# Conv and mixture-of-experts kernel on 8 cores: first gates loaded one tile at a time, high parts on GpSimd, warm-up products in array halves

## Chip, cores and metric

One Trainium2 chip, all 8 of its cores, each with 4 of the 32 images. The metric is the device time of the slowest core in microseconds (us). Before the change it is 476.76 us, the median of 3 runs (475.79 to 476.93).

## What is computed

Two layers on x of 32x64x56x56 floats. The first is a 3x3 convolution with fake quantization: the weights are made ternary, the activations are rounded by a scale of each channel that comes from the maximum over **all** 32 images. The second is a residual mixture of experts on the normalized result.

```
qw  = clip(round(w / ws), -1, 1) * ws             # ws = mean |w|
qx  = round(x * 127 / amax) * amax / 127          # amax: per channel, over all images
y   = conv3x3(qx, qw) + bias
t   = group_norm(y, 32 groups) * scale + bias     # one token of 64 channels for each pixel
top2 of t @ Wg, softmax over the two -> gates     # 8 experts
ye  = (silu(t @ w1[e] + b1[e]) * (t @ w3[e] + b3[e])) @ w2[e] + b2[e]
out = y + sum_e gates[e] * ye[e] + the same form with shared weights, without a gate
```

## The kernel before, in words

**Layout.** An image lies on 128 partitions: even rows of the 64 channels on one half, odd rows on the other, 1568 elements each. It is worked in four tiles of 392. A step is one tile by one expert; expert 0 is the shared one. Image 0 begins with its four shared steps (k = 0 to 3), then come 32 routed steps, in tile order; 36 steps for each image.

**Start.** Every core reads all 32 images once for the maxima (`maxima`, SyncE's queue into `amring`, VectorE reduces). The last reduction lets a chain of small VectorE operations go (`am` to `xs`), then `quant(0, 0)`, a reciprocal, `quant(0, 1)`, `cw_high(0)` (the first conv weights) and so on; ScalarE rounds (`x_round`). TensorE meanwhile multiplies constants: `keep_warm(WARM_LOAD)` when all but a few maxima are read, `keep_warm(WARM_CHAIN)` after the last; 17 products of 128 columns each. `conv_first` waits for the first weights and the first rounded rows.

**Tokens.** fp32 products are made from two fp32r parts. For tile t of image 0, `first_apply(t)` (VectorE) writes the normalized tile to `xn`, `t_high(0, .., t, a)` (ScalarE) writes the rounded high part into `tok`, for the two halves a, and `t_low(0, 0, t, a)` (VectorE) subtracts the two into the low part. `up_g` of step k < 4 waits for tile k's parts. With EARLY_TOKENS = 2 the parts of tiles 0 and 1 are made ahead of the steps; those of tiles 2 and 3 follow in each engine's stream behind step 0 and step 1 (ScalarE: behind `silu(p, k)`, VectorE: behind `hidden(p, k)`). So VectorE makes them behind the hidden product of steps 0 and 1.

**Gates of image 0.** After step 3 TensorE multiplies all tokens by the router (`route`), ScalarE and VectorE find the top two (`top2`, `gates`), and SyncE stores the table to DRAM (`store_gates`) and reads it back, each row broadcast to 64 partitions, into `gb`, a view of `amring` (`load_gates`, two transfers of 784 KB for each tile). Tiles 0 and 1 are loaded one behind the other without a wait; tile 2 follows when tile 0's mixes are done (`gates_free`), and takes its place. The mixes (`mix` on VectorE, `gate` and `add` on GpSimd) multiply an expert's output by its gate and add it; they are in fixed places of each engine's in-order stream, in image 0 from step 17 on, four mixes to three steps, so that the backlog is made good by the image's end. TensorE goes on with `up` and `down` products; the hidden product (`hidden`, VectorE) stands behind the mixes in VectorE's stream.

**After it.** `conv(2, ..)` follows the last step of image 0; from there on the images run alike.

Of the kernel before, what the change touches and what calls it, by code (L numbers as in the profile page):

```python
# [33 lines left out]
TILES = 4  # L34
# [48 lines left out]

EARLY_TOKENS = 2

# [8 lines left out]
H_RING = RUN + 1  # L94
WARM_LOAD, WARM_CHAIN = 17, 17
GATE, UP = 0, 1
# [123 lines left out]
def xn_parts(n, tiles):  # L220

    return tiles if n == 0 else TILES + NH * (n - 1) + -(-tiles * NH // TILES)


# [5 lines left out]
def conv_moe(nc, x, wT, w13, w2, wg, cb, gns, gnb, b13, b2, group, ident, fold, rev, out):  # L230
    ctx = ExitStack()
    with ctx:
# [157 lines left out]
        xn_done = sem("xn_done")  # L390
        th_done = sem("th_done")
        tl_done = sem("tl_done")
        sq_done = sem("sq_done")
# [80 lines left out]
        def _(sp):  # L474
# [66 lines left out]
            def body(p, par, prep, ahead):  # L541
                if p == 0:
                    store_gates(0, 0)
                    sp.wait_ge(gates_out, 16)
                    load_gates(0, 0, 0)
                    load_gates(0, 0, 1)
                gates_free(p, 0)
# [30 lines left out]
        def _(pool):  # L578
# [42 lines left out]
            def affine(n):  # L621

                pool.wait_ge(rstd_done, n + 1)
                pool.wait_ge(th_done, tok_parts(n - 1, TILES, 1))
                pool.wait_ge(xn_done, xn_parts(n - 1, TILES))
# [6 lines left out]
            pool.wait_ge(consts, N_CONST)  # L632
            std(0)
            std(1)
            affine(1)
# [53 lines left out]
        def _(act):  # L689
# [163 lines left out]
            def body(p, par, prep, ahead):  # L853
# [9 lines left out]
                for k in range(STEPS):  # L863
                    silu(p, k)
                    if p == 0 and k + EARLY_TOKENS < TILES:
                        for a in range(2):
                            t_high(0, par, k + EARLY_TOKENS, a)
                    if p == 0 and k == FIRST_ROUTE:
# [33 lines left out]
        def _(dve):  # L902
# [110 lines left out]
            link0_n[0] += 1  # L1013
            quant(0, 1)
            dve.wait_ge(link0, link0_n[0])
            cw_high(0)
            shift(0)
            cw_low(0)
# [32 lines left out]
            def t_low(n, par, j, a):  # L1051

                tiles = TILES // NH if n else 1
                part, half = slice(j * tiles * TN, (j + 1) * tiles * TN), slice(a * C, (a + 1) * C)

                dve.wait_ge(xn_done, xn_parts(n, (j + 1) * tiles))
                dve.wait_ge(th_done, tok_parts(n, (j + 1) * tiles, a))
                dve.tensor_tensor(tok[par][a][(1 - a) * C:(2 - a) * C, part], xn[half, part],  # L1058
                                  tok[par][a][half, part].bitcast(F32), ALU.subtract).then_inc(tl_done, 1)
# [57 lines left out]
            first_affine()  # L1117
            first_apply(0)
            for a in range(2):
                t_low(0, 0, 0, a)  # L1120
            for t in range(1, TILES):
                first_apply(t)
            for t in range(1, EARLY_TOKENS):
                for a in range(2):
                    t_low(0, 0, t, a)
# [64 lines left out]
            def body(p, par, prep, ahead):  # L1190
# [11 lines left out]
                for k in range(STEPS):  # L1202
                    hidden(p, k)
                    for q, j in downs(p, k):
                        if direct(q, j) and place_of(j) < 2:
                            mix(q, q % 2, j)
                    if p == 0 and k + EARLY_TOKENS < TILES:
                        for a in range(2):
                            t_low(0, par, k + EARLY_TOKENS, a)
# [33 lines left out]
        def _(pe):  # L1243
# [68 lines left out]
            def route(n, par):  # L1312

                aux_free(n, "route")

                pe.wait_ge(th_done, tok_parts(n, TILES, 1))
                pe.wait_ge(tl_done, tok_parts(n, TILES, 1))
# [30 lines left out]
            pe.matmul(aux(0, "weights")[:, 0:1], half_sb[:], wsum[:], start=True, stop=True).then_inc(aux_done, 1)  # L1348

            def keep_warm(times):  # L1350

# [6 lines left out]
            keep_warm(WARM_LOAD)  # L1358
            pe.wait_ge(am_read, AM_READS)
            keep_warm(WARM_CHAIN)  # L1360

# [27 lines left out]
            def up_g(p, k, par, conv_before):  # L1389
                if p == 0 and k < TILES:  # L1390

                    pe.wait_ge(th_done, tok_parts(0, k + 1, 1))
                    pe.wait_ge(tl_done, tok_parts(0, k + 1, 1))
# [141 lines left out]
```

## Time and profile before

| | |
|---|---|
| median of 3 runs | 476.76 us |
| the profiled execution, device time | 476.8 us |
| its slowest core (core 2), first to last instruction | 474.9 us |
| spans of its cores | 470.2 to 474.9 us |
| TensorE busy on core 2 | 379.7 us, 80% |
| VectorE, ScalarE, GpSimd busy | 338.4 (71%), 249.2 (52%), 238.0 us (50%) |
| 16 DMA engines, bytes moved | 61.50 MB |

The profile has a page of the slowest core and a trace of every core. A busy time counts an instruction from its start to its modelled end. A view of waits names the instruction that waited and the one that ended the wait; the figures behind it are the sum, the number of waits and the longest. "Issue" of a DMA is the time when SyncE starts it, "to landing" runs from there to the last byte.

### The profile page before, as it was taken

What the parts mean: (1) busy time and instruction counts of PE and PEld (TensorE: products, weight loads), DVE (VectorE), ACT (ScalarE), POOL (GpSimd) and SP (SyncE); (2) the same over time, 40 slices, a digit from 0 to 9 for tenths busy, and PEclk for the clock granted to TensorE, in tenths of its full rate; (3) what the DMA queues carried; (4) which work ended last, traced back from release to release, by engine and by line L of the source; (5) the groups of instructions that cost most, each with busy time, mean ns of one, the idle gap of its engine ahead of it and who ended that gap; (6) DMA issues with size and microseconds to landing.
All of it is one profiled execution on the core that took longest, in us unless ns stands there. A gap on an engine that the chain in (4) does not pass through costs nothing.

```text
span 474.9 us, 9092 instructions; the slowest of 8 cores (470.2 to 474.9 us)
## 1 busy us (share of the span) xinstructions
PE 379.7 (80%) x2102; PEld 300.2 (63%) x2102; DVE 338.4 (71%) x505; ACT 249.2 (52%) x426; POOL 238.0 (50%) x256
## 2 busy tenths in 40 slices
PE   0000000998999799999999999999999999999994
PEld 0000000997867488688877886987787678688682
DVE  1567867937679569966878688377776887666665
ACT  0001000268698577646886565378756555666562
POOL 6002420050010488898367686523876684477673
PEclk9999999999999899999999999999999999999999
DMA  7899999650003909634906090085062307606610
GB/s 203 288 334 298 337 327 330 210 137 1 2 1 77 203 2 217 142 102 97 203 1 148 8 220 18 1 179 121 1 154 68 86 20 161 136 19 137 135 37 17
DMA packets 12849, 61.50 MB, mean 130 GB/s; under 512 B 2816, under 2 KB 5504, under 8 KB 10624
## 3 DMA queue, kind: packets, MB, share of 16 engines
q1 hardware_dynamic: 10992, 59.01, 46.7%
q10 hardware_dynamic: 1808, 1.93, 1.6%
q8 instruction: 20, 0.33, 0.3%
q14 instruction: 29, 0.24, 0.2%
HBM read 54.91 MB, written 3.61 MB: 123 GB/s over the span
## 4 chain that ended last, share of the span: by engine, by line
PE 70%; DMA 17%; DVE 6%; issue 3%; ACT 2%; POOL 1%; POOLq 0%; DVEq 0%; SPq 0%; ACTq 0%
PE slot L1385 41%; DMA amring<-in_x 14%; PE slot L1432 10%; PE ye L1432 9%; PE slot L1248 7%; DVE amall L917 3%; DMA amring<-gates_d 2%; PE ye L1320 1%; DVE h L1137 1%; DVE amall L948 1%; ACT s L836 1%; PE ye L1330 1%; PE ye L1340 1%; POOL pprod L647 0%; ACT yes L849 0%
## 5 line engine op out<-in xcount | busy, mean ns | idle before, releaser
L836 ACT ACTIVATE s<-slot,b_sb 128x392 f32<-128x392 f32 (+1 forms) x252 | 148.1, 631 | 67.2 <-PE slot L1385 53.5
L1137 DVE SCALAR_TENSOR_TENSOR h<-slot,b_sb,s 128x392 f32<-128x392 f32 (+1 forms) x203 | 130.6, 679 | 53.2 <-ACT s L836 47.7
L1385 PE MATMUL slot<-toka,mw 128*128 128x392 f32 x576 | 155.3, 351 | 3.8 <-DVE tokb L1058 1.9
L1385 PE MATMUL slot<-tokb,mw 128*128 128x392 f32 x576 | 150.6, 342 | 0.0
L1385 PEld LDWEIGHTS slot<-toka,mw 128*128 128x128 f32 x576 | 101.8, 188 | 27.2 <-issue 26.5
L1385 PEld LDWEIGHTS slot<-tokb,mw 128*128 128x128 f32 x576 | 104.6, 188 | 2.4 <-issue 2.1
L647 POOL TENSOR_TENSOR pprod<-yes,amring 128x392 f32<-128x392 f32 x51 | 58.2, 1140 | 71.5 <-ACT yes L849 50.6
L661 POOL TENSOR_TENSOR acc<-acc,pprod 128x392 f32<-128x392 f32 x62 | 66.5, 1073 | 13.2 <-POOL pprod L647 13.2
L661 POOL TENSOR_TENSOR acc<-acc,prod 128x392 f32<-128x392 f32 x62 | 65.1, 1050 | 9.9 <-DVE prod L1166 1.3
L917 DVE TENSOR_REDUCE amall<-amring 128x1 f32<-128x1568 f32 x28 | 50.0, 1786 | 21.2 <-DMA amring<-in_x 20.9
L1432 PE MATMUL slot<-h,w_sb 128*64 128x392 f32 x232 | 47.1, 516 | 2.6 <-DVE h L1137 2.5
L1432 PE MATMUL ye<-h,w_sb 128*64 128x392 f32 x232 | 45.0, 498 | 0.0
L849 ACT ACTIVATE yes<-slot,b_sb 128x392 f32<-128x392 f32 x56 | 32.6, 587 | 17.7 <-PE slot L1432 15.8
L1353 PE MATMUL ye<-half_sb 128*128 128x128 f32 x68 | 9.9, 319 | 38.7 <-DVE amall L917 38.7
L1137 DVE SCALAR_TENSOR_TENSOR mstage<-slot,b_sb,s 128x392 f32<-128x392 f32 (+1 forms) x49 | 31.5, 679 | 12.1 <-ACT s L836 11.6
L1348 PE MATMUL ye<-wsum,half_sb 128*128 128x1 f32 x2 | 0.6, 349 | 43.6 <-DVE wsum L928 43.6
L1163 DVE SCALAR_TENSOR_TENSOR prod<-ye,b_sb,amring 128x392 f32<-128x392 f32 x48 | 28.9, 622 | 7.8 <-PE ye L1432 7.1
L1353 PEld LDWEIGHTS ye<-half_sb 128*128 128x128 f32 x68 | 9.7, 234 | 38.8 <-issue 38.8
L1432 PEld LDWEIGHTS ye<-h,w_sb 128*64 128x64 f32 x232 | 17.2, 139 | 22.1 <-issue 22.1
L775 ACT ACTIVATE q_own<-qtmp,magic_sb 128x784 fp32r<-128x784 f32 x6 | 5.6, 947 | 47.5 <-DVE qtmp L979 47.5
L1348 PEld LDWEIGHTS ye<-wsum,half_sb 128*128 128x128 f32 x2 | 0.5, 314 | 43.5 <-issue 43.5
L1432 PEld LDWEIGHTS slot<-h,w_sb 128*64 128x64 f32 x232 | 14.5, 137 | 21.1 <-issue 20.9
(120 smaller groups left out, 364.2 us busy)
## 6 DMA issues: line engine op xcount, KB each, us to landing
amring<-gates_d SPq DMA_DIRECT2D x32, 784.0 KB, 10.1
amring<-in_x SPq DMA_DIRECT2D x29, 784.0 KB, 8.1
out<-acc SPq DMA_DIRECT2D x16, 196.0 KB, 10.2
xin<-in_x SPq DMA_DIRECT2D x3, 784.0 KB, 7.6
q_oth<-q_own SPq DMA_DIRECT2D x6, 391.5 KB, 8.8
amring<-in_x SPq DMA_DIRECT2D x3, 392.0 KB, 7.4
mstage<-in_w ACTq DMA_DIRECT2D x1, 1152.0 KB, 7.1
amring<-in_x SPq DMA_DIRECT2D x2, 196.0 KB, 7.4
```

The source lines that it names most:

```text
L647: pool.tensor_tensor(pprod[:], ye_sb[k % YE_RING][:], gb[t % 2][:, e - 1, :], ALU.mult).then_inc(mixed_p, 1)
L661: pool.tensor_tensor(acc[t][:], acc[t][:], product(p, k)[:], ALU.add).then_inc(acc_done, 1)
L775: act.activation(q_own[n % 2][:, rows, 1:1 + W], rounded_from(n)[:].rearrange("p (j w) -> p j w", w=W)[:, rows], ACT.Identity, bias=magic_ ...
L836: act.activation(s_sb[k % 2][:, a], g_slot(k)[:, a, 0:TN], ACT.Silu, bias=b13_sb[:, expert_of(k), 0:1]).then_inc(s_done, 1 if halves(k) el ...
L849: act.activation(ye_sb[k % YE_RING][:], down_bank(k)[:, 0:TN], ACT.Identity, bias=b2_sb[:, expert_of(k):expert_of(k) + 1]).then_inc(ye_rea ...
L917: dve.tensor_reduce(amall[:, 0, i * AM_RING + j + 1:i * AM_RING + j + 2], amring[:, j, :], AX.X, ALU.max, apply_absolute_value=True).then_ ...
L1137: dve.scalar_tensor_tensor(h_ring(p, k)[:, a], u_slot(k)[:, a, 0:TN], b13_sb[:, expert_of(k), 1:2], s_sb[k % 2][:, a], ALU.add, ALU.mult). ...
L1163: dve.scalar_tensor_tensor(out, down_bank(k)[:, 0:TN], b2_sb[:, e:e + 1], other, ALU.add, op).then_inc(mixed_v, 1)
L1248: ins = pe.matmul(conv_out[t], cw[:, k, hl, dx].rearrange("p a c -> p (a c)"), (q_own, q_oth)[k][n % 2][:, t * TR:(t + 1) * TR, dx:dx + W] ...
L1353: pe.matmul(ye[0][:, 0:P], half_sb[:], half_sb[:], start=True, stop=True)
L1385: ins = pe.matmul(out[:, a, 0:TN], mw[:, expert_of(k), w, part, :], tok[par][a][:, tokens(k)], start=(part == HIGH), stop=(part == LOW))
L1432: ins = pe.matmul(down_bank(k)[a * C:(a + 1) * C, 0:TN], w2_sb[:, expert_of(k), :], h_ring(p, k)[:, a, :], start=True, stop=True)
```

## The change

- `load_gates(0, 0, 1)` on SyncE waits until the two transfers of tile 0 have landed.
- The high parts of tiles 2 and 3 of image 0 are made by GpSimd (`t_high`, one tensor_scalar for each tile and half), behind `std(0)` and ahead of `std(1)`, with a semaphore of their own, `th_first`. ScalarE's four activations for them are gone. Those who waited for `th_done` of these tiles wait for `th_first`.
- EARLY_TOKENS is 3: VectorE makes xn and low parts tile by tile, tiles 0 to 2 ahead of step 0's hidden product, tile 3 behind it.
- `cw_high(0)` stands ahead of `quant(0, 1)` on VectorE.
- The warm-up behind the last maximum is no longer 17 products of 128 columns but 4 products of 392 columns in row halves of the array, 4 of 196 columns in quarters, and 6 of the old kind.

```diff
-EARLY_TOKENS = 2
+EARLY_TOKENS = 3
+HIGH_ON_POOL = 2
-WARM_LOAD, WARM_CHAIN = 17, 17
+WARM_LOAD, WARM_CHAIN = 17, 6
+def th_parts(n):
+    return tok_parts(n, TILES, 1) - 2 * (TILES - HIGH_ON_POOL)
...
@@ block.sync, body @@
                     load_gates(0, 0, 0)
+                    sp.wait_ge(gb_in[0], 32)
                     load_gates(0, 0, 1)
...
@@ block.gpsimd @@
             std(0)
+            def t_high(t, a):
+                part, half = slice(t * TN, (t + 1) * TN), slice(a * C, (a + 1) * C)
+                pool.tensor_scalar(tok[0][a][half, part], x1[0][half, part], gain[half, 0:1], shift_sb[half, 0:1],
+                                   ALU.mult, ALU.add).then_inc(th_first, 1)
+            pool.wait_ge(affine_done, 1)
+            pool.wait_ge(conv_read, TILES)
+            for t in range(HIGH_ON_POOL, TILES):
+                for a in range(2):
+                    t_high(t, a)
             std(1)
...
@@ block.scalar, body @@
                     silu(p, k)
-                    if p == 0 and k + EARLY_TOKENS < TILES:
-                        for a in range(2):
-                            t_high(0, par, k + EARLY_TOKENS, a)
...
@@ block.vector @@
-            quant(0, 1)
             dve.wait_ge(link0, link0_n[0])
             cw_high(0)
+            quant(0, 1)
             shift(0)
...
             first_affine()
-            first_apply(0)
-            for a in range(2):
-                t_low(0, 0, 0, a)
-            for t in range(1, TILES):
+            for t in range(EARLY_TOKENS):
                 first_apply(t)
-            for t in range(1, EARLY_TOKENS):
                 for a in range(2):
                     t_low(0, 0, t, a)
...
                     if p == 0 and k + EARLY_TOKENS < TILES:
+                        first_apply(k + EARLY_TOKENS)
                         for a in range(2):
                             t_low(0, par, k + EARLY_TOKENS, a)
...
@@ block.tensor @@
+            warm = wstage[:].rearrange("p a b c -> p (a b c)")
+            def warm_by_rows(pairs):
+                for _ in range(pairs):
+                    for a in range(2):
+                        pe.matmul(ye[a][:, 0:TN], half_sb[a * C:(a + 1) * C, :], warm[a * C:(a + 1) * C, 0:TN],
+                                  start=True, stop=True)
+            def warm_by_quarters(n):
+                for m in range(2):
+                    for a in range(2):
+                        pe.matmul(ye[a][m * C:(m + 1) * C, 0:n], half_sb[a * C:(a + 1) * C, 0:C],
+                                  warm[a * C:(a + 1) * C, 0:n], start=True, stop=True)
...
             keep_warm(WARM_LOAD)
             pe.wait_ge(am_read, AM_READS)
+            warm_by_rows(2)
+            warm_by_quarters(TN // 2)
             keep_warm(WARM_CHAIN)
```

## Rows read from the trace of the kernel before

**Rows 1.** View of the cores: span of each and mean granted TensorE clock.

```profile
core 0: 471.8 us, clock 0.997
...
core 2: 474.9 us, clock 0.994
...
core 5: 472.9 us, clock 0.999
```

**Rows 2.** Waits, core 2, 88 to 215 us: sum, times, longest.

```profile
DVE prod L1166 <- DMA amring<-gates_d: 3.0, 1, 3.0
...
PE slot L1432 <- DVE h L1137: 2.5, 1, 2.5
```

**Rows 3.** Core 2, one stretch: length, busy PE, PEld, DVE, ACT, POOL; clock; DMA.

```profile
162.00:166.00 4.00, 3.95 (x14) 1.88 (x16) 2.72 (x4) 1.17 (x2) 3.51 (x4) 0.57 0.93 198
```

**Rows 4.** Core 2: first router products; conv of image 2 (ns min/median/max, starts).

```profile
L1320 PE MATMUL ye<-toka,wg_r x4: 338/340/345, 120.3 to 121.4; 128*128 128x392 f32 x4
...
L1248 PE MATMUL slot<-q_own,cw x24: 342/348/453, 205.6 to 213.3; 128*128 128x392 f32 x24
```

**Rows 5.** The same two lines on core 0, and its wait for the gates.

```profile
L1320 PE MATMUL ye<-toka,wg_r x4: 338/340/345, 119.9 to 120.9; 128*128 128x392 f32 x4
...
L1248 PE MATMUL slot<-q_own,cw x24: 342/347/451, 202.1 to 209.8; 128*128 128x392 f32 x24
...
DVE prod L1166 <- DMA amring<-gates_d: 1.3, 1, 1.3
```

**Rows 6.** The same on core 5.

```profile
L1320 PE MATMUL ye<-toka,wg_r x4: 337/340/345, 120.3 to 121.4; 128*128 128x392 f32 x4
...
L1248 PE MATMUL slot<-q_own,cw x24: 342/348/451, 203.2 to 210.9; 128*128 128x392 f32 x24
...
DVE prod L1166 <- DMA amring<-gates_d: 2.3, 1, 2.3
```

**Rows 7.** Gate loads on SyncE, core 2: tile 0, image 0, with its transfers' landing.

```profile
L520 SPq DMA_DIRECT2D amring<-gates_d x2: 467/528/590, 148.4 to 148.9; - x2
...
DMA to landing us min/median/max: 7.7/9.7/11.7
```

**Rows 8.** The same, core 2: landing of a pair loaded alone at 250.9 and 251.4.

```profile
DMA to landing us min/median/max: 7.3/8.9/10.6
```

**Rows 9.** Timeline, core 2, token phase: start, us, instruction [idle before <- what ended it].

```profile
110.33 1.27 DVE L1048 TENSOR_SCALAR xn<-x,gain,shift_sb 128x392 f32<-128x392 f32 x3
...
111.35 0.71 ACT L746 ACTIVATE tokb<-x,shift_sb,gain 64x392 fp32r<-64x392 f32 x1
...
111.59 0.52 PE L1385 MATMUL slot<-toka,mw 128*128 128x392 f32 x2
...
112.23 0.56 DVE L1058 TENSOR_TENSOR tokb<-xn,tokb 64x392 fp32r<-64x392 f32 x1
...
113.73 1.16 DVE L1137 SCALAR_TENSOR_TENSOR h<-slot,b_sb,s 128x392 f32<-128x392 f32 x2 [0.94 <-ACT s L836]
...
118.76 0.60 PE L1385 MATMUL slot<-toka,mw 128*128 128x392 f32 x2 [0.76 <-DVE tokb L1058]
...
130.17 0.55 POOL L619 TENSOR_TENSOR rstd<-gvar,mhalf_sb 128x1 f32<-128x1 f32 x1 [23.00 <-ACT gvar L722]
```

**Rows 10.** GpSimd by line, core 2, up to 130 us: busy, mean ns.

```profile
L605 POOL TENSOR_SCALAR wq<-wq,ws 128x576 f32<-128x576 f32 x1 | 2.2, 2216 | 0.2 <-POOL wq L603 0.2
...
L601 POOL TENSOR_SCALAR wq<-wstage,rws 128x576 f32<-128x576 f32 x1 | 0.7, 740 | 14.7 <-DVE rws L934 14.7
```

**Rows 11.** Timeline, core 2, start of the convolution and a run of down products.

```profile
91.88 1.80 ACT L775 ACTIVATE q_own<-qtmp,magic_sb 128x784 fp32r<-128x784 f32 x2 [47.48 <-DVE qtmp L979]
...
93.16 4.68 PE L1248 MATMUL slot<-q_own,cw 128*128 128x392 f32 x24 [0.42 <-DVE cw L996]
...
122.52 1.49 PE L1432 MATMUL ye<-h,w_sb 128*64 128x392 f32 x8
```

**Rows 12.** Timeline, core 1: the 17 warm-up products behind the last maximum.

```profile
88.20 4.03 PE L1353 MATMUL ye<-half_sb 128*128 128x128 f32 x34 [0.25 <-DVE amall L948]
```

More of the change, by code:

```diff
@@ L391, in conv_moe @@
         th_done = sem("th_done")
+        th_first = sem("th_first")
         tl_done = sem("tl_done")
@@ L623, in affine @@
                 pool.wait_ge(rstd_done, n + 1)
-                pool.wait_ge(th_done, tok_parts(n - 1, TILES, 1))
+                pool.wait_ge(th_done, th_parts(n - 1))
+                pool.wait_ge(th_first, 2 * (TILES - HIGH_ON_POOL))
                 pool.wait_ge(xn_done, xn_parts(n - 1, TILES))
@@ L1056, in t_low @@
                 dve.wait_ge(xn_done, xn_parts(n, (j + 1) * tiles))
-                dve.wait_ge(th_done, tok_parts(n, (j + 1) * tiles, a))
+                if n:
+                    dve.wait_ge(th_done, tok_parts(n, (j + 1) * tiles, a) - 2 * (TILES - HIGH_ON_POOL))
+                elif j < HIGH_ON_POOL:
+                    dve.wait_ge(th_done, tok_parts(0, j + 1, a))
+                else:
+                    dve.wait_ge(th_first, 2 * (j - HIGH_ON_POOL) + a + 1)
                 dve.tensor_tensor(tok[par][a][(1 - a) * C:(2 - a) * C, part], xn[half, part],
@@ L1314, in route @@
                 aux_free(n, "route")
-                pe.wait_ge(th_done, tok_parts(n, TILES, 1))
+                pe.wait_ge(th_done, th_parts(n))
+                pe.wait_ge(th_first, 2 * (TILES - HIGH_ON_POOL))
                 pe.wait_ge(tl_done, tok_parts(n, TILES, 1))
@@ L1390, in up_g @@
                 if p == 0 and k < TILES:
-                    pe.wait_ge(th_done, tok_parts(0, k + 1, 1))
+                    if k < HIGH_ON_POOL:
+                        pe.wait_ge(th_done, tok_parts(0, k + 1, 1))
+                    else:
+                        pe.wait_ge(th_first, 2 * (k - HIGH_ON_POOL) + 2)
                     pe.wait_ge(tl_done, tok_parts(0, k + 1, 1))
```

## Prediction

> **What bounds the kernel now.** I read the view of the cores first, since the metric is the slowest. Core 2 takes 474.9 us, core 0 471.8 and core 5 472.9 [rows 1]; all have the same program, so something costs core 2 about 3 us that core 0 does not pay. The waits of core 2 between the last maximum and the conv of image 2 name it: VectorE stood 3.0 us at its first mix, for the gates that come back from DRAM, and TensorE then 2.5 us for the hidden product that stands behind this mix in VectorE's stream [rows 2]. Right after this idle time the granted clock is 0.57 of full speed over 162 to 166 us, that is, TensorE ran at 1.2 GHz instead of 2.4 for most of it [rows 3]: (1 - 0.57) x 4 = 1.7 us of work lost.
>
> To see what of this reaches the end I cut each core's span in four: start to the first conv product (C), C to the first router product (R), R to the conv of image 2, and from there to the end. On core 2 C is 93.16 [rows 11], R 120.3, conv of image 2 at 205.6 [rows 4]. So R to conv 2 takes 85.3 us, and the rest 474.9 - 205.6 = 269.3. On core 0 the same two are 202.1 - 119.9 = 82.2 and 471.8 - 202.1 = 269.7, with a wait for the gates of 1.3 us [rows 1, 5]; on core 5 203.2 - 120.3 = 82.9 and 269.7, with 2.3 us [rows 1, 6]. The last part is alike everywhere, hence what is gained before conv 2 is gained at the end. The third part is 82.2 at a wait of 1.3, 82.9 at 2.3, and 85.3 at 3.0 with the clock's fall. The step from 2.3 to 3.0 us of wait costs 2.4 us, 1.7 of it the clock.
>
> **The change, part by part.**
>
> *Gates of tile 1 behind tile 0.* The second transfer of tile 0 was issued at 148.9 and landed 11.7 us later, at 160.6, with tile 1's two transfers behind it on the same 16 engines [rows 7]. A pair loaded alone landed 10.6 us after its second issue [rows 8]. That pair shared its time with a store of 196 KB, and here nothing else moves, so the gain lies between 1.1 us and about 2; I take 1.5. Core 2's wait goes from 3.0 to 1.5 us, core 5's to 0.8, core 0's to none. Core 0 shows that a wait of 1.3 leaves the third part at 82.2, and TensorE's idle time in it is then short enough that no fall of the clock follows. Even at the low end, a wait of 1.9, core 2 would be between cores 0 and 5 (82.2 to 82.9). For core 2 the third part goes from 85.3 to 82.1: 3.2 us. Below a wait of 1.3 no row shows the third part. From 2.3 to 1.3 it shrinks by 0.7 only, so it flattens; I count no further gain (bounds: 0 and the 1.3 us themselves). Core 5 gains 0.8, core 0 nothing or 0.1. The price of the new wait: on SyncE tile 1's load, then the wait for tile 2's place, are queued behind it. Tile 1 is then issued near 159 and lands by the same 10.6 us near 170. Its first user is the mix of step 12, behind the eight mixes of tile 0. Four mixes go to three steps, so these are six steps, and a step of the third part takes 82.2 / 32 = 2.6 us on average: some 15 us after the gates' arrival, or 174. Tile 1 costs nothing; were that cover gone, it would be paid one for one on both engines.
>
> *High parts by GpSimd, tokens tile by tile.* TensorE idles 0.76 us before step 3 at 118.76, for the last low part, and before step 2 in the same way [rows 9]. The low parts wait for ScalarE's high parts, 0.71 us each, of which four stand between the silus of steps 0 to 2. These four go away: 2.8 us of ScalarE, which is not what ends last here. GpSimd has nothing to do in the 23 us up to 130.17 [rows 9], from 107.2 on, so its four lie beside other work. Their price there: a tensor_scalar of the same form (L601: two operands, multiply then add) takes 0.74 us for 576 elements, another form 2.22 us [rows 10]; for 392 elements that is 0.50 or 1.51 us. I take 0.5, the same form: four of them, from 107.9 on, end near 110.1, ahead of the 113.2 at which VectorE wants the first. On VectorE xn of tile 1 to 3 costs 1.27 / 3 = 0.42 us each and a low part 0.56 [rows 9]. In the new order: tile 0 as now (its low parts end at 110.3, where xn 1 to 3 begin), xn 1 and the low parts of tile 1, bounded by ScalarE's high part that ends at 112.06, to 112.8 as now; then xn 2 and two low parts, 0.42 + 1.12 and the gaps, to about 114.4. The hidden product of step 0 started at 113.73 and takes 1.16 [rows 9]; now it runs 114.5 to 115.7. Then xn 3 and its low parts to 117.3, the hidden product of step 1 to 118.5, against 117.3 now. So what is late next is not the tokens but these hidden products: step 3 of TensorE can start at 118.0 instead of 118.76, and its second half, which comes 0.45 us behind the first, at 118.6 instead of 119.2. The router, right behind step 3, starts 0.6 us earlier (0.2 to 1.0). All cores gain this, as R moves and the gate path with it.
>
> The low part's 0.56 us is with GpSimd idle. What they take beside a GpSimd operation, this stage does not show. If each of tile 0's two low parts is held up by a whole operation of 0.5 us, they end at 111.3, and TensorE, whose step 0 begins at 111.59 [rows 9], still finds them; so up to there the cost is nothing.
> The Trainium skill (SBUF — State Buffer, "Who interferes with whom") speaks against this part: a VectorE instruction with two inputs in SBUF and a GpSimd instruction that reads SBUF take an exclusive port pair, and the second one waits for the whole of the first. By it the low parts of tile 0 would be the ones held up, and the sum stays the same as long as a GpSimd operation is short; it is the rival below when it is long.
>
> *Conv weights ahead of rows.* The first conv product at 93.16 was released by the weights; the first rounded half image ends about 0.95 us after 91.88, near 92.8, so it is late next, and with the same 0.25 us from release to start TensorE begins at 93.1 [rows 11]. The second half is quantized 0.6 us later and rounded by 94.05, and TensorE wants it after 6 products, at 94.2. I count 0.05 us (0 to 0.15).
>
> *Warm-up products.* 17 products now take 4.03 us, 0.23 each [rows 12]; 6 take 1.4. A product of 392 columns in column halves takes 8 instructions in 1.49 us for 4 products, so 0.37 us each with two side by side, and 0.7 alone [rows 11]. Row halves do not occur in the trace. If they overlap like column halves, 4 of them take 1.4 us, and 4 quarters of 196 columns 0.4 to 0.7; if nothing overlaps, 2.8 and 1.4. The whole is 3.2 to 5.6 us against 4.03, or from -0.8 to +1.6 us on TensorE. I take 3.3, as the row nearest is that of column halves. On core 2 the old ones ended 0.42 us ahead of 93.16 [rows 11], so they began near 88.7; the new ones end at 92.0, 1.1 us ahead of the conv: nothing gained, nothing lost. The long end ends at 94.3 and delays the conv by 1.2 us.
> The Trainium skill (TensorEngine Tiling (Array Packing), "Key Properties") lets tiles run in parallel but has a change of tiling mode drain the array; by it three changes would be paid here, which the 1.1 us ahead of the conv can hold.
>
> **Sum.** C 93.1, plus 27.15 - 0.6 = 26.55 to R, plus 82.1, plus 269.3 gives 471.1 for core 2; for core 5, which starts its conv like core 2, 93.1 + 26.55 + 82.1 + 269.7 = 471.4, and this is then the slowest. Against 474.9 that is -3.5 us. The profiled execution took 476.8, 1.9 more than its slowest core; 471.4 + 1.9 = 473.3, and as its time is within 0.1 of the median, I forecast 473.3 for the median too.
>
> **The rivals.**
> *A. The clock falls in the convolution.* Half the array's work and 1 us of idle stand ahead of it. Against it: core 5 waited 2.3 us for its gates and its mean clock stayed at 0.999, core 2's is 0.994 [rows 1, 6]. For it: no row shows what array halves count for. Price, by the fall that is there: 1.7 us [rows 3] on the slowest core: 475.0.
> *B. Row halves do not overlap.* 1.2 us: 474.5.
> *C. The first gates come no sooner*, since transfers already run in order and tile 1's barely disturb tile 0's: then the clock's fall stays, only 0.65 us are gained: 476.15. Against it: 10.6 for a pair alone against 11.7.
> *D. GpSimd holds up VectorE*, the slower side. If a high part takes 1.5 us, as the slower form would, and the two engines really exclude each other, then they alternate: low parts of tile 0 end at 112.1, those of tile 1 at 116.3, of tile 3 at 120.7, the hidden product of step 1 at 121.9 instead of 118.5. R comes 3.4 us later than forecast, and TensorE, which would end step 0 near 114.0, idles 2.3 us before step 1, nearly the 2.5 us after which core 2's clock fell [rows 2]: 1.7 more. 473.3 + 3.4 + 1.7 = 478.4, slower than before; without the fall 476.7. It decides from about 1.2 us for a high part on. Against it: the row of the same form has 0.5.
>
> **How the numbers follow.** Forecast 0.60, A 0.13, B 0.10, C 0.09, D 0.05, and 0.03 for a larger gain (a third part below 82.1 as GpSimd starts its mixes sooner). The range of the forecast itself, from its terms (tokens 0.2 to 1.0, third part 80.8 to 82.6, conv start), is 471.6 to 474.1. To leave out no more than 2 in 10 it must take in A and B: 471.4 to 475.3. A difference of 0.3%, 1.4 us, is about what can be told from no change: faster, below 475.3, holds the forecast, A, B and the larger gain less a little, 0.82; C and half of D are the same, 0.13; slower 0.05.
>
> **What would show each step.** Gates: tile 0's second transfer lands 10 to 10.6 us after its issue; VectorE's wait for them on core 2 is near 1.5 us; the clock stays at full speed there on every core; spans of the cores lie within 1.5 us of each other but for their start; no mix waits for tile 1. Tokens: GpSimd's four operations take about 0.5 us each; TensorE waits before steps 2 and 3 for hidden products, not for low parts; R minus C is 26.5. Warm-up: it ends near 92.0 and the granted clock stays full in the conv. The prediction is wrong if the third part stays above 83 with a wait under 2 us, if R minus C is not below 27, or if the convolution starts after 93.3 by its own fault.

## The result, and the profile after

Over seven runs of each kernel in turn on one chip, the changed kernel took 474.93 us (474.30 to 475.66), the kernel before 476.76: a ratio of 0.9961, with a 95% interval of 0.9947 to 0.9975. The change makes the kernel faster by 1.8 us. The forecast was 473.3, a gain of 3.5: the direction was right, the size twice what came, and the time lies in the stated range (471.4 to 475.3) but above the range of the forecast case itself (to 474.1). Now and then an execution of any of these kernels is some per cent longer, with a lower clock on the cores of a die; such executions are left out of the numbers here and below.

The profiled execution took 474.3 us; it is the fastest of the seven. The view of the cores, which answers to [rows 1]:

```profile
core 3: 472.7 us, clock 0.998
...
core 5: 472.1 us, clock 0.997
```

The core that stood out at 474.9 us is gone, and no mean clock is below 0.996. The slowest is now core 3, and in this execution the odd cores (472.1 to 472.7) are all longer than the even ones (469.9 to 471.2); that comes back below. Waits of core 3 between 88 and 215 us (engine, what stood still, what it waited for: sum, times, longest), which answer to [rows 2]:

```profile
DVE prod L1187 <- DMA amring<-gates_d: 2.0, 1, 2.0
...
PE slot L1426 <- ACT yes L872: 1.6, 1, 1.6
PE slot L1476 <- DVE h L1158: 1.5, 1, 1.5
```

The wait for the gates fell from 3.0 to 2.0 us, not to the 1.5 of the forecast, and TensorE's wait behind it from 2.5 to 1.5. The stretch of [rows 3] on core 3 (length; busy PE, PEld, DVE, ACT, POOL; granted clock; DMA), and the two cuts of the span that answer to [rows 4]:

```profile
162.00:166.00 4.00, 4.00 (x25) 2.92 (x21) 2.31 (x4) 3.27 (x6) 3.71 (x4) 1.00 0.95 232
```

```profile
L1343 PE MATMUL ye<-toka,wg_r x4: 342/342/344, 120.0 to 121.1; 128*128 128x392 f32 x4
...
L1270 PE MATMUL slot<-q_own,cw x24: 342/347/456, 203.0 to 210.6; 128*128 128x392 f32 x24
```

The granted clock there is 1.00 where it was 0.57, and TensorE runs 25 instructions in the 4 us instead of 14. R to the conv of image 2 (the prediction's third part) takes 203.0 - 120.0 = 83.0 us. The same on core 0, which answers to [rows 5], first the load of tile 0's gates with its landing:

```profile
L528 SPq DMA_DIRECT2D amring<-gates_d x2: 467/534/601, 148.1 to 148.6; - x2
...
DMA to landing us min/median/max: 6.1/7.7/9.3
```

```profile
L1343 PE MATMUL ye<-toka,wg_r x4: 337/340/345, 119.9 to 121.0; 128*128 128x392 f32 x4
...
L1270 PE MATMUL slot<-q_own,cw x24: 342/348/453, 201.5 to 209.1; 128*128 128x392 f32 x24
...
DVE prod L1187 <- DMA amring<-gates_d: 0.6, 1, 0.6
```

Here the second transfer lands 9.3 us after its issue, and the third part is 81.6. On core 3 it is issued 0.1 us later, as R is, and lands after 10.7, which answers to [rows 7]:

```profile
L528 SPq DMA_DIRECT2D amring<-gates_d x2: 468/522/576, 148.2 to 148.7; - x2
...
DMA to landing us min/median/max: 7.5/9.1/10.7
```

Cores 0 to 7, third part against VectorE's wait for the gates: 81.6 and 0.6; 82.0 and 1.6; 81.8 and 0.8; 83.0 and 2.0; 81.4 and 0.6; 82.5 and 1.7; 81.7 and 0.8; 82.9 and 2.0. So with the clock full a microsecond of wait still costs about one. The part behind conv 2 is 269.6 to 269.9 everywhere; before it was 269.7 to 269.8 on six cores and 269.3 on the two where the clock had fallen (2 and 6).

The token phase on core 3, timeline (start, duration, engine, line, instruction, idle time before it and what ended that), which answers to [rows 9]:

```profile
108.04 0.88 POOL L649 TENSOR_SCALAR toka<-x,gain,shift_sb 64x392 fp32r<-64x392 f32 x1 [0.83 <-DVE shift_sb L1057]
...
109.02 1.06 POOL L649 TENSOR_SCALAR tokb<-x,gain,shift_sb 64x392 fp32r<-64x392 f32 x1
109.05 0.56 DVE L1083 TENSOR_TENSOR toka<-xn,toka 64x392 fp32r<-64x392 f32 x1 [0.58 <-ACT toka L769]
...
109.78 0.70 DVE L1083 TENSOR_TENSOR tokb<-xn,tokb 64x392 fp32r<-64x392 f32 x1 [0.18 <-ACT tokb L769]
...
111.63 0.52 PE L1426 MATMUL slot<-toka,mw 128*128 128x392 f32 x2
...
112.24 0.56 DVE L1083 TENSOR_TENSOR tokb<-xn,tokb 64x392 fp32r<-64x392 f32 x1
...
112.84 0.48 DVE L1068 TENSOR_SCALAR xn<-x,gain,shift_sb 128x392 f32<-128x392 f32 x1
...
114.68 1.16 DVE L1158 SCALAR_TENSOR_TENSOR h<-slot,b_sb,s 128x392 f32<-128x392 f32 x2
...
115.45 0.60 PE L1426 MATMUL slot<-toka,mw 128*128 128x392 f32 x2 [0.21 <-DVE h L1158]
...
117.59 2.23 DVE L1158 SCALAR_TENSOR_TENSOR h<-slot,b_sb,s 128x392 f32<-128x392 f32 x4
...
118.36 0.60 PE L1426 MATMUL slot<-toka,mw 128*128 128x392 f32 x2 [1.07 <-DVE h L1158]
...
120.05 0.34 PE L1343 MATMUL ye<-toka,wg_r 128*128 128x392 f32 x1
```

TensorE now waits for hidden products (L1158) before steps 2 and 3, no longer for low parts. From step 0 to the router it takes 120.05 - 111.63 = 8.42 us; before it was 8.7 [rows 4, 9]. And TensorE ahead of the router, which answers to [rows 11, 12]:

```profile
88.71 1.59 PE L1379 MATMUL ye<-wstage,half_sb 64*128 64x392 f32 x8 [1.02 <-DVE amall L968]
90.23 0.56 PE L1386 MATMUL ye<-wstage,half_sb 64*64 64x196 f32 x8
90.72 1.60 PE L1392 MATMUL ye<-half_sb 128*128 128x128 f32 x12
93.00 4.89 PE L1270 MATMUL slot<-q_own,cw 128*128 128x392 f32 x24 [0.67 <-ACT q_own L798]
```

The warm-up ends at 92.32, 3.6 us after its start, and the first conv product now waits 0.67 us for the rounded rows instead of the weights. No pause shows where the products change from halves to quarters and back to the whole array: each group starts just before the modelled end of the one ahead.

### The profile page after: what moved, and what is told of

Its sections match the earlier page's. It is cut to its first block, busy times and chain, and to the rows that moved or that the text cites. A ratio compares the mean times of both kernels' runs of the same rounds, so it can differ in the third digit from the quotient of the medians.

```text
span 472.7 us, 9086 instructions; the slowest of 8 cores (469.9 to 472.7 us)
## 1 busy us (share of the span) xinstructions
PE 378.1 (80%) x2096; PEld 297.0 (63%) x2096; DVE 336.3 (71%) x505; ACT 246.5 (52%) x422; POOL 242.5 (51%) x260
## 4 chain that ended last, share of the span: by engine, by line
PE 72%; DMA 17%; DVE 5%; issue 3%; ACT 1%; SPq 0%; POOLq 0%; DVEq 0%; POOL 0%; ACTq 0%
PE slot L1426 42%; DMA amring<-in_x 15%; PE slot L1476 10%; PE ye L1476 9%; PE slot L1270 7%; DVE amall L937 3%; DMA amring<-gates_d 2%; PE ye L1343 1%; PE ye L1353 1%; DVE h L1158 1%; PE ye L1363 1%; DMA gates_d<-gT 0%; DVE amall L968 0%; ACT s L859 0%; ACT tokb L769 0%
## 5 line engine op out<-in xcount | busy, mean ns | idle before, releaser
L1158 DVE SCALAR_TENSOR_TENSOR h<-slot,b_sb,s 128x392 f32<-128x392 f32 (+1 forms) x203 | 130.5, 680 | 53.9 <-ACT s L859 48.4
L1476 PE MATMUL slot<-h,w_sb 128*64 128x392 f32 x232 | 45.9, 505 | 1.5 <-DVE h L1158 1.5
L872 ACT ACTIVATE yes<-slot,b_sb 128x392 f32<-128x392 f32 x56 | 32.5, 587 | 16.1 <-PE slot L1476 14.2
L1158 DVE SCALAR_TENSOR_TENSOR mstage<-slot,b_sb,s 128x392 f32<-128x392 f32 (+1 forms) x49 | 31.5, 679 | 11.8 <-ACT s L859 11.6
L1392 PE MATMUL ye<-half_sb 128*128 128x128 f32 x46 | 7.2, 326 | 37.5 <-DVE amall L937 37.5
L1392 PEld LDWEIGHTS ye<-half_sb 128*128 128x128 f32 x46 | 6.8, 238 | 37.9 <-issue 37.9
## 6 DMA issues: line engine op xcount, KB each, us to landing
amring<-gates_d SPq DMA_DIRECT2D x32, 784.0 KB, 10.7
```

The costliest lines, as they stand in the source:

```text
L872: act.activation(ye_sb[k % YE_RING][:], down_bank(k)[:, 0:TN], ACT.Identity, bias=b2_sb[:, expert_of(k):expert_of(k) + 1]).then_inc(ye_rea ...
L1158: dve.scalar_tensor_tensor(h_ring(p, k)[:, a], u_slot(k)[:, a, 0:TN], b13_sb[:, expert_of(k), 1:2], s_sb[k % 2][:, a], ALU.add, ALU.mult). ...
L1392: pe.matmul(ye[0][:, 0:P], half_sb[:], half_sb[:], start=True, stop=True)
L1476: ins = pe.matmul(down_bank(k)[a * C:(a + 1) * C, 0:TN], w2_sb[:, expert_of(k), :], h_ring(p, k)[:, a, :], start=True, stop=True)
```

## The experiments

Experiments 1, 2, 3 and 7 ran on one chip, 4, 5, 6 and 8 on a second, 9, 10 and 11 on a third, each group with its own runs of the kernel before. The median of that differed from chip to chip (476.76 us in the section on the result, 474.7 to 475.0 here), so each result is given as its ratio to the kernel before on its own chip, with a 95% interval.

**1. The change without the order of the loads.**

```
             sp.wait_ge(gates_out, 16)
             load_gates(0, 0, 0)
-            sp.wait_ge(gb_in[0], 32)
             load_gates(0, 0, 1)
```

> The changed kernel with tile 1's gates loaded right behind tile 0's again, without the wait. In the changed kernel the worst core waited 2.0 us for the gates, with tile 0's second transfer landing 10.7 us after its issue, and its third part (first router product to the conv of image 2) was 83.0 us. Theory: the order of the loads is worth about 1 us of landing on the slow cores (11.7 instead of 10.7) and nearly all of the gain. Then here the landing is 10 to 11.7 us, the worst core waits 3 us, its third part is 85 with the clock fallen, and the time is 476.5, the kernel before less 0.3. Rival: the landing depends on the other cores and not on tile 1's transfers. Then it is 9.3 to 10.7 here too, and the time stays at 474.9.

Measured 0.9996 (0.9985 to 1.0008): the gain is gone with this one line. On core 0 the waits (same columns as above) and the stretch where the clock falls:

```profile
DVE prod L1185 <- DMA amring<-gates_d: 2.8, 1, 2.8
...
PE slot L1474 <- DVE h L1156: 2.4, 1, 2.4
```

```profile
161.00:165.00 4.00, 4.00 (x15) 1.72 (x14) 1.97 (x3) 1.76 (x4) 3.71 (x4) 0.58 0.77 158
```

Its third part is 85.4 us, as on core 2 before, and cores 4 and 7 stand at 85.4 and 84.8 with waits of 2.8 and 2.5; the cores with waits of 1.0 to 1.3 stand at 81.9 to 82.1. Core 2 is the exception: with the same wait of 2.8 and nearly the same idle time of TensorE its clock stays full, and its third part is 83.6:

```profile
PE slot L1474 <- DVE h L1156: 2.3, 1, 2.3
```

```profile
161.00:165.00 4.00, 4.00 (x24) 2.79 (x21) 2.31 (x3) 3.38 (x6) 3.71 (x4) 1.00 0.75 155
```

Without the order of the loads nothing of the gain is left that can be told from zero.

**2. That wait alone, in the kernel before.** The same line added, nothing else.

> The kernel before with the one wait on SyncE ahead of tile 1's gates, nothing else. Theory: nearly all of the gain: the landing is 9.3 to 10.7 us, third parts 81.4 to 83.0, no fall of the clock behind the gates; time 475.1, that is 1.6 to 1.8 under the kernel before. Rival (the other parts matter as forecast, 0.65 us): 475.6.

Measured 0.9983 (0.9968 to 0.9997). Core 3, waits:

```profile
DVE prod L1168 <- DMA amring<-gates_d: 1.9, 1, 1.9
...
PE slot L1387 <- DVE tokb L1060: 1.9, 2, 1.1
```

Landings fall into two groups, 9.3 to 9.6 us after the second issue and 10.5 to 10.9, as in the changed kernel. The third part is at most 83.0, and no core shows the fall. The old wait for the low part (tokb) is there. The gain is 0.8 us (0.1 to 1.5), half of what was expected, but its interval and the whole change's overlap (0.9968 to 0.9997 against 0.9947 to 0.9975). Behind R the two kernels do not differ: the longest third part is 83.0 in both and the last part 269.6 to 269.8 here. What the rest of the change adds can therefore only lie ahead of R.

**3. The tokens alone.** The changed kernel without the order of the loads, with the conv weights behind the rows and the 17 old warm-up products.

> The kernel before with the token part alone: high parts of tiles 2 and 3 by GpSimd, tokens tile by tile, three tiles ahead of step 0. Order of the conv weights, warm-up products and gate loads as before. Theory from the trace of the changed kernel: VectorE's hidden products, 1 us later each, take back most of the forecast 0.6 us: start of step 0 to the router 8.42 us instead of 8.69, first conv product to the router 26.85 us instead of 27.1, time 476.5. Rival (step 0 of TensorE itself was delayed by GpSimd beside VectorE): conv to step 0 grows from 18.4 to 18.6, and the router stays at 27.05.

Measured 0.9988 (0.9974 to 1.0002). Core 2, first conv product and first router products:

```profile
92.80 4.68 PE L1268 MATMUL slot<-q_own,cw 128*128 128x392 f32 x24
```

```profile
L1341 PE MATMUL ye<-toka,wg_r x4: 338/340/345, 119.6 to 120.7; 128*128 128x392 f32 x4
```

R - C is 119.6 - 92.8 = 26.8 us, 0.3 less than in the kernel before and in experiment 2 (27.1). (In experiment 1, which has the tokens too, it is 27.05, as the conv weights take 0.2 back; see experiment 4.) The tokens are worth this much, and it cannot be told from nothing in the total, the more so as the gates still cost core 2 a third part of 85.8.

**4. The conv weights ahead of the rows, alone.**

```
-            quant(0, 1)
             dve.wait_ge(link0, link0_n[0])
             cw_high(0)
+            quant(0, 1)
```

> The kernel before with cw_high(0) ahead of quant(0, 1), nothing else. From the last maximum to the first conv product 4.28 us instead of 4.46, but from there to step 0 of TensorE 18.6 instead of 18.4, as the second half of the rows is rounded 0.2 us too late for the seventh product. Net nothing: step 0 starts 22.9 us behind the last maximum as before, time the same as before. Rival (the 18.6 of the changed kernel came from GpSimd's high parts): 18.4 here, and 0.2 us gained.

Measured 0.9997 (0.9982 to 1.0013). Core 6, timeline:

```profile
90.60 0.63 DVE L979 TENSOR_SCALAR qtmp<-xin,xs 128x784 f32<-128x784 f32 x1 [0.18 <-DVE xs L966]
...
92.42 4.88 PE L1248 MATMUL slot<-q_own,cw 128*128 128x392 f32 x24
97.14 4.58 PE L1248 MATMUL slot<-q_oth,cw 128*128 128x392 f32 x24
```

The conv starts 1.82 us after the quantization; with the rows first it is 2.0. But its first half takes 4.88 us instead of 4.68, since the second half of the rows is now the late one. The second half starts 97.14 - 90.60 = 6.54 us behind the quantization, against 6.53 on this core in the kernel before: what is gained at the start is handed back within 24 products. It also makes R - C 0.2 us longer (27.3), as C comes that much earlier.

**5. The old warm-up back.** The changed kernel with `WARM_CHAIN` 17 and no row halves or quarters.

> The changed kernel with the old warm-up behind the last maximum, 17 products of 128 columns. In the changed kernel the new ones took 3.7 us and TensorE then idled 0.66 us. Theory: both end ahead of the conv, and the granted clock stays full either way: no change in any stage. Rival: the old ones (4.03 us) are in the way of a conv that now starts 4.28 us behind the last maximum, and cost up to 0.1 us.

Measured 0.9974 (0.9962 to 0.9986); on other chips the changed kernel with the new one had 0.9961 and 0.9969 (experiment 9). R - C is 27.0 to 27.1, third parts are 81.9 to 83.3. The new warm-up products do nothing that can be measured.

**6. Tile 0's gates in two pieces.** If the remaining wait is the length of the load, the experts that are mixed first should have theirs first.

```
+            def load_part(low, high, arrived):
+                for a in range(2):
+                    sp.dma_start(gb[0][a * C:(a + 1) * C, low:high, :],
+                                 gates_d[0, a, low:high, :].unsqueeze(0).broadcast_to([C, high - low, TN])
+                                 ).then_inc(arrived, 16)
-                    load_gates(0, 0, 0)
+                    load_part(0, 4, gb_first)
+                    load_part(4, E, gb_in[0])
```

The mixes of experts 1 to 4 wait for `gb_first`, all else as before.

> The changed kernel with tile 0's gates of image 0 loaded in two pieces, experts 1 to 4 first, with a semaphore of their own for their mixes, then 5 to 8, then tile 1. The first piece should land 6 to 7 us after its second issue instead of 9.3 to 10.7, ahead of VectorE, so the wait of up to 2.0 us is gone on every core. Theory A (the wait is paid by TensorE): third part 81.4 everywhere instead of up to 83.0, 1.3 us under the changed kernel. Theory B (from the run without any wait, where the third part was 82.2 on every core: GpSimd that starts its mixes sooner gets in VectorE's way): third part 82.2, 0.7 us under the changed kernel.

Measured 0.9921 (0.9906 to 0.9937), 470.69 us against 474.69, a larger gain than either theory said. Core 0: the second transfer of the first piece, the first mixes on GpSimd and VectorE, and the two cuts:

```profile
L544 SPq DMA_DIRECT2D amring<-gates_d x1: 590/590/590, 147.1 to 147.1; - x1
...
DMA to landing us min/median/max: 7.8/7.8/7.8
```

```profile
155.16 1.04 POOL L687 TENSOR_TENSOR pprod<-yes,amring 128x392 f32<-128x392 f32 x1 [13.33 <-DMA amring<-gates_d]
...
155.82 0.79 DVE L1204 TENSOR_TENSOR prod<-yes,amring 128x392 f32<-128x392 f32 x1
```

```profile
L1360 PE MATMUL ye<-toka,wg_r x4: 342/342/344, 118.5 to 119.6; 128*128 128x392 f32 x4
...
L1287 PE MATMUL slot<-q_own,cw x24: 342/348/456, 199.8 to 207.5; 128*128 128x392 f32 x24
```

The piece lands at 154.9, ahead of VectorE's first mix, and VectorE waits for it on no core; GpSimd, with nothing else to do, still does. The third part is 199.8 - 118.5 = 81.3, and 81.0 to 81.3 on all eight cores, where it was 81.4 to 83.0. Part of this is another stall: TensorE's wait near 189 to 192 us for an eviction by ScalarE is 0.9 to 1.0 us on every core here, where it was 1.6 on seven of the eight (experiment 8).

**7. No load of gates ahead of the mixes at all.** SyncE fills the places of tiles 0 and 1 from an input array before it stores the table, and their loads from DRAM go. The outputs of these tiles are mixed with other numbers, at the same cost of computation.

> The changed kernel with the gates of tiles 0 and 1 of image 0 read from an input array before the gate table is stored, so no mix waits for gates; the computed table is stored and not used for these two tiles, whose outputs are therefore mixed with other numbers. It shows the floor of the third part at a wait of zero. Theory: the wait is paid one for one by TensorE (0.9 to 1.6 us of a third part of 81.4 to 83.0), behind it a second stall of 1.6 us at 187 to 193 us remains: third part 81.4 on every core, slowest core 1.5 us under the changed kernel, time 473.4. Rival (the stage takes up what comes earlier, as the forecast had it): third part 82.0, time 474.3.

Measured 0.9945 (0.9927 to 0.9963). Nothing waits for gates, and yet the third part is 82.2 to 82.3 on every core, 1 us more than in experiment 6: the expected 81.4 did not come, the rival's 82.0 nearly. Timeline of core 4:

```profile
141.31 2.38 DVE L1084 TENSOR_TENSOR toka<-xn,toka 64x784 fp32r<-64x784 f32 x1
...
141.83 1.03 POOL L671 TENSOR_TENSOR pprod<-yes,amring 128x392 f32<-128x392 f32 x1
...
143.72 1.69 DVE L1084 TENSOR_TENSOR tokb<-xn,tokb 64x784 fp32r<-64x784 f32 x1
...
146.21 0.60 PE L1427 MATMUL slot<-toka,mw 128*128 128x392 f32 x2 [0.74 <-DVE h L1159]
```

The same two low parts in the changed kernel, core 3, while GpSimd still waits for its gates:

```profile
142.83 1.39 DVE L1083 TENSOR_TENSOR toka<-xn,toka 64x784 fp32r<-64x784 f32 x1
...
144.25 0.97 DVE L1083 TENSOR_TENSOR tokb<-xn,tokb 64x784 fp32r<-64x784 f32 x1
```

GpSimd, let go at once, starts its mixes 13 us earlier, at 141.8, beside VectorE's low parts of image 1. These take 2.38 and 1.69 us instead of 1.39 and 0.97, so VectorE loses 1.7 us, and TensorE waits 0.74 us at 146.2 for a hidden product behind them. In experiment 6 the mixes begin at 155.2, when those low parts are done. The third part is as long as with a wait of 1.3 us before the change [rows 5]. (That GpSimd beside the low parts is the cause rests on these durations; no run held GpSimd back with the gates there, and experiment 6 differs from this one in its loads too.)

**8. ScalarE's late eviction.** On core 3 TensorE also waits 1.6 us near 192 for an eviction (L872). The chain of work that ended last shows there, in order, VectorE's `dl` and ScalarE's eviction, which TensorE's next products wait for:

```profile
191.79 1.01 DVE dl L1113
...
193.02 0.60 ACT yes L872
```

The eviction stands in ScalarE's stream behind the tanh that waits for `dl`. The experiment puts the tanh a step later: `AT_TANH` 31 to 32, for all images.

> The changed kernel with ScalarE's tanh of the next image's gates one step later (step 32 instead of 31, of every image), so behind the evictions of step 31 instead of ahead of them. In the changed kernel TensorE waits 1.6 us near 192 us for an eviction that stands behind this tanh, and the tanh for VectorE's difference dl, which took 1.0 us beside GpSimd. Theory: this second stall goes, third parts are 1.0 to 1.6 us shorter (81.4 on the slowest core instead of 83.0), time 1.2 us under the changed kernel. Rival: VectorE is full there (9.7 of 10 us) and the stall only moves to its hidden product: no change.

Measured 0.9994 (0.9983 to 1.0005), which is no better than the changed kernel and probably worse: that had 0.9961 and 0.9969 on other chips, and 0.9974 on this one with the old warm-up (experiment 5). The wait for the eviction goes, but on core 2, waits from 150 to 215 us:

```profile
PE slot L1426 <- DVE h L1158: 1.1, 1, 1.1
```

a wait of 1.1 for VectorE has taken its place, the third parts are as before (81.5 to 83.1), and the last part, where the later tanh holds for the other images too, grows from 269.7 to 271.0 us. The wait that was seen was not the one that bounds, and the step costs 1.3 us elsewhere.

**9. The change once more**, as the comparison for 10 and 11.

> The changed kernel as it is, once more, on the chip and in the rounds of the two that follow. As on record: 0.996 of the kernel before (0.9947 to 0.9975).

Measured 0.9969 (0.9953 to 0.9985), third parts 81.5 to 83.1: the result repeats on another chip.

**10. The two pieces alone, in the kernel before.** Experiment 6's loads, and nothing else of the change.

> The kernel before with the gates of tile 0 in two pieces and tile 1's behind them, nothing else of the change. Theory: with the wait gone the third part is 81.1 on every core as with the whole change, and the other parts are worth 0.05 us (router 27.1 us behind the first conv product instead of 27.05, conv 4.46 behind the last maximum instead of 4.28, step 0 of TensorE 18.4 instead of 18.6): time like the split on top of the change, 0.992 of the kernel before. Rival: the other parts bring their 0.65 us as forecast: 0.9935.

Measured 0.9925 (0.9899 to 0.9950); third parts 80.7 to 81.0, R - C 27.1. All that experiment 6 had over the kernel before comes from the loads; tokens, conv weights and warm-up add nothing that shows. From R to the end this kernel even takes less, 350.0 to 350.3 us against 350.5 to 350.9 in experiment 6, which is more than the others gain ahead of R (C comes 0.2 us and R another 0.05 us sooner there).

**11. The pieces without the wait between the tiles.** Experiment 6, with tile 1's load issued right behind the second piece.

> The changed kernel with tile 0's gates in two pieces, but tile 1's gates issued right behind them, without the wait on SyncE. Theory: only the first piece has to come early, and tile 1's transfers, three issues behind it, slow it by less than 1 us; it lands ahead of VectorE, third part 81.1, 0.992 of the kernel before, and the wait of the change is worth nothing once the pieces are small. Rival: the second piece (expert 5 on) now comes too late for its mixes, or GpSimd waits: third part above 81.5.

Measured 0.9923 (0.9897 to 0.9949), third parts 81.0 to 81.3, no wait for gates. Once the piece that is needed first is small and in front, the wait on SyncE is worth nothing that shows: what matters here is what lies ahead of the needed bytes.

## Why the prediction was right in direction and twice too large

The forecast of the slowest core was 471.4 us, measured 472.7. By its own terms: C 93.1, measured 93.0; R - C 26.55, measured 27.0 to 27.1; third part 82.1, measured 83.0 (core 3); last part 269.7, measured 269.7. The error is +0.9 in the third part and +0.5 in R - C. That C agrees is chance: it was worked out for core 5, and in this one execution C lies between 91.6 and 93.5 over the cores, as the last maximum comes at other times. From the slowest core to the device time the prediction added 1.9 us and 1.6 were needed, and the profiled execution lies 0.6 us under the median of the seven: 1.3 - 0.3 + 0.6 is the 1.6 us between 473.3 and 474.9.

**Gates, the choice of 1.5 us (missed by 0.5).** The step took a gain "between 1.1 us and about 2", from a pair alone that lands after 10.6 [rows 8], and chose 1.5 since nothing else moves here. The pair landed after 10.7 on cores 3 and 7, so the lower bound was the value, and the wait was 2.0, not 1.5. That this agrees with the 10.6 of [rows 8] is partly chance: the pairs loaded alone at the same place, 246 to 251 us, took 9.8 to 11.2 over the eight cores, and one core's value was taken for the size.

**Gates, the third part at that wait (missed by the rest).** The prediction put even a wait of 1.9 "between cores 0 and 5 (82.2 to 82.9)", and read from these two that the part flattens below 2.3. It had looked at one stall of TensorE and not at the second, near 192 us, for ScalarE's eviction. Before, core 0 has 0.9 us at the first and this at the second:

```profile
PE slot L1385 <- ACT yes L849: 1.6, 1, 1.6
```

and core 5 has 2.0 and this:

```profile
PE slot L1385 <- ACT yes L849: 1.0, 1, 1.0
```

Less both stalls, the third part is 82.2 - 2.5 = 79.7 on core 0 and 82.9 - 3.0 = 79.9 on core 5, and in the changed kernel 79.9 on core 3 (83.0 - 1.5 - 1.6), 79.7 on core 5 (82.5 - 1.2 - 1.6) and between 79.7 and 80.3 on all eight. So a wait is paid nearly in full, and nothing flattens: at one and the same second stall of 1.6 us the third part goes from 81.4 to 83.0 as the wait goes from 0.6 to 2.0. Core 5 had only looked cheap for its wait before, because its second stall was the shorter. With the change its gate wait fell by 0.6 us, its stall behind the mix by 0.8, and its second stall grew by 0.6: only 0.4 us reached the third part (82.9 to 82.5). Why the second stall is 1.6, 1.0 or 0.5 us no run settles; experiment 8 shows that moving the tanh brings another wait in its place. The 0.03 that the prediction left for "a larger gain" (a part below 82.1) came on five cores, and not on the slowest.

**Gates, the clock (held).** The granted clock is 1.00 where it was 0.57, and experiment 1 brings both wait and fall back on three cores, but on a fourth the wait without the fall. On the slowest core the third part fell by 2.3 us, 85.3 to 83.0: 1.7 of clock and 1.0 of the stall behind the mix, less 0.6 at the second stall (1.0 before, 1.6 now), is 2.1. **The cover for tile 1 (held):** it landed at 167 to 171 and no mix waited.

**Tokens (right kind, half the size).** The order in which things became late was as stated, hidden products in place of low parts. But counted from step 0, step 3 came 0.44 us earlier instead of 0.76, and the router 0.27 instead of 0.6. Experiment 3 measures 0.26 to 0.3 for the part alone. The size failed in VectorE's own chain, at "0.42 + 1.12 and the gaps". The low parts of tile 1 end at 112.24 + 0.56 = 112.80, just as forecast. From there to the hidden product of step 0 the prediction left 1.7 us, and it took 114.68 - 112.80 = 1.88: xn takes 0.48 us from start to end (0.42 was the mean of three that overlap), and the low part behind it waits another 0.17 us for it. The same comes again at tile 3, so step 1's hidden product starts at 117.59 instead of 117.3 and step 3 at 118.36 instead of 118.0. The other 0.2 of the missing 0.5 in R - C is the next point. The prediction had named "R minus C is not below 27" as a sign that it is wrong; it is 27.05 on core 3, so by that sign this part failed.

GpSimd had a share in none of this, though it was slower than counted. Its high parts were put at 0.5 us and took 0.88, 1.06, 0.86 and 0.67; beside them low parts on VectorE, put at 0.56, took 0.70 and 0.74, and xn of tile 1 took 0.73. All of it is over by 111.79 and hidden behind ScalarE's high parts of tile 1, which pace the low parts until 112.80 as before [rows 9].
By the Trainium skill (SBUF — State Buffer, "Who interferes with whom") a VectorE instruction with two inputs in SBUF and a GpSimd instruction that reads SBUF wait for each other, the second for the whole of the first. The trace agrees in part. GpSimd's second high part starts at 109.02 beside a low part at 109.05 and takes 1.06, just 0.50 + 0.56, though it was the first of the two by 0.03 us. VectorE's low part at 109.78, which by the rule would wait for GpSimd's end at 110.08, is 0.14 us longer and not 0.30.

**Conv weights (held in sum, not in place).** Put at 0.05 us; the second half of the conv starts 6.54 against 6.53 behind the quantization, so 0. But the prediction set this only into C, and did not carry the later second half into R - C: "TensorE wants it after 6 products, at 94.2" was too tight a fit, and the first half of the conv grew by 0.2 us, which is the missing 0.2 in R - C.

**Warm-up (held).** Row halves overlap: 4 products in 1.59 us, put at 1.4; the whole took 3.6 us, put at 3.3, and ended 0.68 us ahead of the conv. Nothing gained or lost that can be measured (experiment 5).

**The rivals.** A (clock in the conv) and B (halves one after the other) did not come. C (gates no sooner) did not come as such, but its reason holds in part: a transfer behind another delays it little, 1.0 us here. D (GpSimd holds VectorE up) had a mechanism that did occur, by 0.14 to 0.18 us for a low part, but nothing waited for it here; its high parts stayed below the 1.2 us from which it would have decided.

## What to carry to other kernels

Before ordering transfers by waits, ask how many bytes lie ahead of the first ones needed: to cut the load in two was worth 3.5 to 4 us, to hold back what lies behind it 0.8 (0.1 to 1.5), and with the cut the holding back was worth nothing that shows. Where the metric is the slowest core, read the stage on all eight cores and subtract every stall of the bounding engine in it, not only the one that the change is about. When an operation's price is the mean of a run of them, add what one alone takes from start to end and the wait of the next one for it. And work that becomes ready earlier runs beside something else: look at what the freed engine will sit beside, above all for GpSimd and VectorE.

## What the runs showed that was not expected

The same two transfers have two landing times. With nothing behind them, the second of tile 0's gates in image 0 lands 9.3 to 9.6 us after its issue on some cores and 10.3 to 10.9 on others; with tile 1 behind it, before the change, 9.8 to 10.0 and 10.5 to 11.7. In the changed kernel the slow one is, within each pair of cores (0 and 1, 2 and 3, and so on), the one whose convolution starts later: of 0 and 1 core 1 (C 93.5 against 92.9, landing 10.3 against 9.3), of 2 and 3 core 3. In the kernel before it is so in three pairs; in the fourth, 0 and 1, the two start within 0.07 us of each other and land after 10.0 and 10.5. That the partner's transfers stand ahead would fit, but no run kept a partner silent, and this stays open.

GpSimd and VectorE side by side: a low part of 784 columns 2.38 us instead of 1.39, a high part on GpSimd up to 1.06 where the row of the same form gave an estimate of 0.5.

The length of TensorE's stall alone does not say whether the clock falls. Stalls of 2.3 to 2.4 us were followed by a granted clock of about 0.58 over 4 us on core 0 in experiment 1 and by none on core 2 of the same run; on core 7 there a stall of 2.0 was followed by a fall. No stall behind the mix of 1.9 us or less was followed by one, in any of these runs. So the order of the loads, with its 1.5 us, is on the safe side of what was seen, but the 1.7 us of clock are gained only on a core and in an execution where the clock would have fallen.
